# Per-tile fetch of an expert's up weights, with the weights as the standing operand

**Trace summary.** One profiled execution on the slowest core, in us unless ns is written; L12 is line 12 of the kernel. 1 busy time (PEld: TensorE's weight loads), 2 busy tenths in 40 slices (PEclk: granted clock), 3 DMA queues, 4 the chain that ended last, 5 costly groups with the idle time before them and its releaser, 6 DMA issues.

```text
span 1672.4 us, 38633 instructions
## 1 busy us (share of the span) xinstructions
PE 1606.9 (96%) x11269; PEld 1276.6 (76%) x11270; DVE 984.9 (59%) x2782; ACT 918.1 (55%) x2103; POOL 894.1 (53%) x1086
## 2 busy tenths in 40 slices
PE   6999999999999999999999999973999999999997
PEld 2787878787877888788877888862877878787786
DVE  2467777777777777777777777773333333333332
ACT  4566666666666666666666666631434334343432
POOL 6555666566656666566656665512434444443432
PEclk9999999999999999999999999995999999999999
DMA  5000001100100000000110010000111111111110
GB/s 228 10 21 27 20 23 25 28 19 19 28 28 19 19 24 23 28 19 19 28 28 19 19 26 22 11 20 22 34 41 38 42 38 42 38 41 39 35 34 11
DMA packets 46389, 52.42 MB, mean 31 GB/s; under 512 B 24165, under 2 KB 36586, under 8 KB 45952
## 3 DMA queue, kind: packets, MB, share of 16 engines
q1 hardware_dynamic: 34608, 33.01, 7.0%
q0 software_dynamic: 11152, 18.46, 3.8%
q10 hardware_dynamic: 576, 0.27, 0.1%
HBM read 33.49 MB, written 19.68 MB: 32 GB/s over the span
## 4 chain that ended last, share of the span: by engine, by line
PE 92%; POOL 2%; DVE 2%; issue 2%; DMA 2%; ACT 1%; SPq 0%; POOLq 0%; ACTq 0%; DVEq 0%
PE side_ps L845 20%; PE score_ps L906 14%; PE side_ps L875 7%; PE bank L1054 5%; PE bank L1074 5%; PE bank L1078 5%; PE bank L1045 5%; PE score_ps L1045 5%; PE bank L925 5%; PE side_ps L877 3%; PE bank L938 3%; PE side_ps L1064 3%; PE bank L926 2%; PE bank L942 2%; PE bank L850 2%
## 5 line engine op out<-in xcount | busy, mean ns | idle before, releaser
L379 POOL TENSOR_TENSOR sq<-xl 128x374 f32<-128x374 f32 x256 | 205.9, 809 | 232.2 <-ACT xl L481 229.1
L516 ACT ACTIVATE prob<-score_ps,neg_max 128x187 f32<-128x187 f32 x756 | 272.5, 414 | 65.8 <-DVE neg_max L710 61.9
L906 PE MATMUL score_ps<-xnT,qx 128*128 128x187 f32 x1512 | 304.5, 324 | 0.0
L710 DVE TENSOR_REDUCE neg_max<-score_ps 128x2 f32<-128x374 f32 x378 | 206.4, 546 | 156.6 <-PE score_ps L906 149.1
L906 PEld LDWEIGHTS score_ps<-xnT,qx 128*128 128x128 f32 x1512 | 245.9, 190 | 38.6 <-issue 0.6
L447 POOL DMA_INDIRECT z<-row_store,tile_ids x101 | 103.5, 1024 | 269.9 <-DVE h_raw L822 257.6
L845 PE MATMUL side_ps<-sq,w_out_c 128*128 128x374 f32 x496 | 206.1, 497 | 6.4 <-POOL sq L379 6.4
L419 POOL TENSOR_TENSOR z_sum<-z_sum,z 128x374 f32<-128x374 f32 x192 | 185.4, 978 | 43.0 <-ACT z L481 42.0
L481 ACT ACTIVATE xl<-side_ps,b_in_sb 128x374 f32<-128x374 f32 x248 | 142.1, 573 | 118.6 <-PE side_ps L845 113.1
L638 DVE COPY qx<-side_ps 128x384 f32<-128x384 f32 x256 | 142.4, 556 | 107.2 <-PE side_ps L877 97.5
L481 ACT ACTIVATE z<-side_ps,b_out_sb 128x374 f32<-128x374 f32 x248 | 142.5, 574 | 96.6 <-PE side_ps L845 92.6
(11 more groups left out here) (155 smaller groups left out, 3241.5 us busy)
## 6 DMA issues: line engine op xcount, KB each, us to landing
xin<-in_xT SPq DMA_DIRECT2D x32, 374.0 KB, 3.0
row_store<-rows SPq DMA_DIRECT2D x64, 128.0 KB
w_sb<-in_w SPq DMA_DIRECT2D x3, 2048.0 KB, 14.4
row_store<-rows SPq DMA_DIRECT2D x32, 64.0 KB
row_store<-rows SPq DMA_DIRECT2D x32, 59.0 KB
tile_ids<-lists SPq DMA_DIRECT2D x101, 0.5 KB, 2.0
z<-row_store,tile_ids POOLq DMA_INDIRECT x101, 2.8
out_rows<-h_raw,tile_ids POOLq DMA_INDIRECT x101, 2.3
```

Of the source, the lines that this page charges most:

```text
L379: gp.tensor_tensor(sq[i][:, h, :], xl[i][:, h, :], xl[i][:, h, :], ALU.mult).then_inc(s["squared"], 1)
L516: e = act.activation(prob[hp % 2][:, row, half * SECOND:half * SECOND + TOK], scores_in(c, n)[:, t, :], ACT.Exp, bias=neg_max[:, n % 4, t: ...
L710: dve.tensor_reduce(neg_max[:, n % 4, :], scores_in(c, n), AX.X, ALU.max, negate=True)\
L906: v = pe.matmul(out[:, t, :], q, xnT[p][:, half * SECOND:half * SECOND + TOK], start=True, stop=True)
```

**Starting point.**

- time, median of 3 runs: 1672.13 us (1671.18 to 1672.42)
- profiled execution: its own time, and the span of its trace: 1674.19 us, 1672.4 us
- TensorE (PE) busy: 1606.9 us, 96%
- TensorE weight loads (PEld): 1276.6 us, 76%
- VectorE (DVE) busy: 984.9 us, 59%
- ScalarE (ACT) busy: 918.1 us, 55%
- GpSimd (POOL) busy: 894.1 us, 53%
- chain that ended last: PE 92%
- second phase, window 1400 to 1640 us: PE 240.00 of 240.00 us, DVE 80.10, ACT 94.85, POOL 98.84; granted clock 1.00; 38 GB/s

**Reference program.**

```python
h = tok(x)                                  # 64 x 187 tokens of 128 numbers (frames 0 to 373, pooled by 2)
h = h + attn(layernorm(h))
xf = layernorm(h).reshape(-1, 128)          # 11968 tokens
logits = xf @ gate_w.T                      # 8 experts
wts, idx = top_k(logits, 1)                 # one expert a token; its softmax weight is 1
hid = silu(xf @ w1[e].T) * (xf @ w3[e].T)   # 512 inner values, expert e of the token
y = hid @ w2[e].T
y = y + gelu(xf @ sw1.T) @ sw2.T            # shared expert, 512 inner values
out = h + y
```

**Patch.** The up weights of an expert (w1 and w3, 256 KB each) are no longer all loaded at the start. SyncE loads them for each tile into one of four slots (up_w), once the up products of the tile that had the slot are done, and in the same order loads the token lists. In the up products the weights now stand in the array and the transposed rows move, in pieces of 128 inner values, so that the product comes out with the inner values on the partitions. VectorE's product then is the operand that the down product takes: the transposes of the hidden values on TensorE and ScalarE's copy of them are gone, and so are the waits for them. PE's loop body has eight tiles before and after; SyncE's loop has eight tiles too, of both kinds of loads.

```diff
--- before.py
+++ after.py
@@ -67,6 +67,9 @@
 FIRST_FULL, LAST_FULL = 4, PAIRS - 4
 BANKED = 4
 LISTED = 8
+STAGED = 4
+AHEAD = 5
+TURNS = (TILES - LISTED) // LISTED
 
 
 def wait(eng, sem, count):
@@ -139,8 +142,7 @@
         q_sb = sb("q_sb", [128, HEADS, D])
         v_sb = sb("v_sb", [128, HEADS * HD])
         gate_sb = sb("gate_sb", [128, E])
-        w1_sb = sb("w1_sb", [128, E * INNER])
-        w3_sb = sb("w3_sb", [128, E * INNER])
+        up_w = [sb(f"up_w{i}", [128, 2, INNER]) for i in range(STAGED)]
         w2_sb = sb("w2_sb", [128, E * INNER])
         sw1_sb = sb("sw1_sb", [128, INNER])
         sw2_sb = sb("sw2_sb", [128, INNER])
@@ -226,9 +228,9 @@
         got = [z[i][:, :, :].rearrange("p a n -> p (a n)")[:, 0:2 * D] for i in range(BANKED)]
         xgT = [xn[:, i, :] for i in range(2)]
         res = [h_raw[:, i, :] for i in range(2)]
-        half_tanh, gate_u, hidT, *double = (
-            m[:, :, :].rearrange("p a n -> p (a n)")[:, 0:INNER] for m in (*sq, *xl[0:3]))
-        hid, shared = double[0:2], double[2:4]
+        half_tanh, gate_u, *double = (
+            m[:, :, :].rearrange("p a n -> p (a n)")[:, 0:INNER] for m in (*sq, *xl[0:2]))
+        hidT, shared = double[0:2], double[2:4]
 
         bank = [ctx.enter_context(nc.psum_tensor(f"bank{i}", [128, 512], F32)) for i in range(4)]
         score_ps = ctx.enter_context(nc.psum_tensor("score_ps", [128, 1024], F32))
@@ -237,7 +239,7 @@
         mix_ps, b_ps = side_ps[:, 0:512], side_ps[:, 512:1024]
 
         up_ps = (pT0_ps, pT1_ps, score_ps[:, 0:512], score_ps[:, 512:1024])
-        sh_ps, hidT_ps, y_ps = pv_ps, mix_ps, d_ps
+        sh_ps, y_ps = pv_ps, d_ps
 
         def mix_bank(a, u):
 
@@ -281,9 +283,10 @@
             "istop_ok", "chosen_ok", "rank_mm", "place_ok", "placeof_ok", "placef_ok", "placei_ok",
             "next_ok", "ids_stepped", "ids_ok", "scattered",
             "table_step", "table_ok",
-            "up_mm", "sh_mm", "x_tr", "xgT_ok", "tanh_ok", "gelu_ok", "gate_ok", "hid_ok", "hid_tr",
-            "hidT_ok", "down_mm", "res_ok")}
+            "up_mm", "sh_mm", "x_tr", "xgT_ok", "tanh_ok", "gelu_ok", "gate_ok", "hid_ok",
+            "down_mm", "res_ok")}
         ids_in = [sem(f"ids_in{i}") for i in range(LISTED)]
+        up_in = [sem(f"up_in{i}") for i in range(STAGED)]
         got_in = [sem(f"got_in{i}") for i in range(BANKED)]
         stored = [sem(f"stored{i}") for i in range(2)]
 
@@ -297,8 +300,6 @@
             sp.dma_start(q_sb[:, :, :], q_w).then_inc(s["attn_weights"], 16)
             sp.dma_start(v_sb[:, :], v_w).then_inc(s["attn_weights"], 16)
             sp.dma_start(gate_sb[:, :], gate_w).then_inc(s["attn_weights"], 16)
-            sp.dma_start(w1_sb[:, :], w1).then_inc(s["expert_weights"], 16)
-            sp.dma_start(w3_sb[:, :], w3).then_inc(s["expert_weights"], 16)
             sp.dma_start(w2_sb[:, :], w2).then_inc(s["expert_weights"], 16)
             sp.dma_start(sw1_sb[:, :], sw1).then_inc(s["shared_weights"], 16)
             sp.dma_start(sw2_sb[:, :], sw2).then_inc(s["shared_weights"], 16)
@@ -335,7 +336,33 @@
                 place_t = sp.value_load(tab_row[0:1, bass.ds(t, 1)], min_val=0, max_val=(E + 1) * CAP_TILES - 1)
                 sp.dma_start(tile_ids[n][:, :], lists[bass.ds(place_t * 128, 128), :]).then_inc(ids_in[n], 16)
 
-            tiles(sp, load_ids, ready=lambda: sp.wait_ge(s["table_ok"], 4))
+            def stage(t, slot):
+
+                wait_apart(sp, s["up_mm"], (t - STAGED + 1) * 2, s["table_ok"])
+                w = sp.value_load(tab_w[0:1, bass.ds(t, 1)], min_val=0, max_val=(E - 1) * INNER)
+                for i, w_up in enumerate((w1, w3)):
+                    sp.dma_start(up_w[slot][:, i, :], w_up[:, bass.ds(w, INNER)]).then_inc(up_in[slot], 16)
+
+            for t in range(AHEAD):
+                load_ids(t, t, 0)
+                if t == 0:
+                    sp.wait_ge(s["table_ok"], 2)
+                if t < STAGED:
+                    stage(t, t)
+            sp.wait_ge(s["table_ok"], 4)
+            for t in range(STAGED, LISTED - AHEAD + STAGED):
+                stage(t, t % STAGED)
+                load_ids(t + AHEAD - STAGED, t + AHEAD - STAGED, 0)
+            first = LISTED - AHEAD + STAGED
+            with sp.Fori(0, TURNS) as turn:
+                for n in range(LISTED):
+                    stage(turn * LISTED + (first + n), (first + n) % STAGED)
+                    load_ids(turn * LISTED + (LISTED + n), n, turn + 1)
+            for t in range(first + TURNS * LISTED, TILES):
+                stage(t, t % STAGED)
+                u = t + AHEAD - STAGED
+                if u < TILES:
+                    load_ids(u, u % LISTED, u // LISTED)
 
             for par in range(2):
                 sp.wait_ge(stored[par], 16 * ((TILES + 1 - par) // 2))
@@ -553,9 +580,6 @@
 
             def step2(t, n, turn):
                 activate(t + 1, n + 1)
-                wait(act, s["hid_tr"], t + 1)
-                wait(act, s["down_mm"], t)
-                act.activation(hidT[:, :], hidT_ps[:, :], ACT.Copy).then_inc(s["hidT_ok"], 1)
                 activate_shared(t + 1, n + 1)
                 xgT_copy(t + 2, n)
 
@@ -810,8 +834,8 @@
                    .then_inc(s["gate_ok"], 1)
                 wait(dve, s["gate_ok"], t + 1)
                 wait(dve, s["up_mm"], t * 2 + 2)
-                wait(dve, s["hid_tr"], t - 1)
-                dve.scalar_tensor_tensor(hid[n % 2][:, :], gate_u[:, :], 0.5, up_ps[2 + n % 2][:, :], ALU.mult, ALU.mult)\
+                wait(dve, s["down_mm"], t - 1)
+                dve.scalar_tensor_tensor(hidT[n % 2][:, :], gate_u[:, :], 0.5, up_ps[2 + n % 2][:, :], ALU.mult, ALU.mult)\
                    .then_inc(s["hid_ok"], 1)
 
             def step2(t, n, turn):
@@ -1021,7 +1045,7 @@
             iterations(pe, step)
 
 
-            pe.wait_ge(s["expert_weights"], 48)
+            pe.wait_ge(s["expert_weights"], 16)
             pe.wait_ge(s["shared_weights"], 32)
             pe.wait_ge(s["table_ok"], 4)
 
@@ -1034,17 +1058,19 @@
                     wait(pe, s["xgT_ok"], t)
                     pe.transpose(b_ps[:, 0:128], got[n % BANKED][:, 0:D], ident[:, :]).then_inc(s["x_tr"], 1)
 
-            def up(t, n):
+            def up(t, n, turn):
 
                 if not has(t):
                     return
-                w = expert(t)
                 wait(pe, s["xgT_ok"], t + 1)
                 wait(pe, s["hid_ok"], t - 1)
-                for i, w_sb in enumerate((w1_sb, w3_sb)):
-                    pe.matmul(up_ps[2 * i + n % 2][:, :], xgT[n % 2][:, :], w_sb[:, bass.ds(w, INNER)],
-                              start=True, stop=True).then_inc(s["up_mm"], 1)
-                return w
+                slot = n % STAGED
+                pe.wait_ge(up_in[slot], (turn * (LISTED // STAGED) + n // STAGED + 1) * 32)
+                for i in range(2):
+                    for c in range(NC):
+                        m = pe.matmul(up_ps[2 * i + n % 2][:, c * 128:c * 128 + 128],
+                                      up_w[slot][:, i, c * 128:c * 128 + 128], xgT[n % 2][:, :], start=True, stop=True)
+                    m.then_inc(s["up_mm"], 1)
 
             def up_shared(t, n):
                 if not has(t):
@@ -1056,32 +1082,23 @@
                 m.then_inc(s["sh_mm"], 1)
 
             def step2(t, n, turn):
-                nonlocal w_held
-                w, w_held = w_held, up(t + 1, n + 1)
-                wait(pe, s["hid_ok"], t + 1)
-                wait_apart(pe, s["hidT_ok"], t, s["table_ok"])
-                for c in range(NC):
-                    tr = pe.transpose(hidT_ps[:, c * 128:c * 128 + 128], hid[n % 2][:, c * 128:c * 128 + 128],
-                                      ident[:, :])
-                tr.then_inc(s["hid_tr"], 1)
+                w = expert(t)
+                up(t + 1, n + 1, turn)
                 up_shared(t + 1, n + 1)
                 rows_T(t + 2, n + 2, turn)
-                if n == 0:
-                    w = expert(t)
                 wait(pe, s["gelu_ok"], t + 1)
                 wait(pe, s["res_ok"], t)
                 for c in range(NC):
                     pe.matmul(y_ps[:, 0:D], shared[n % 2][:, c * 128:c * 128 + 128],
                               sw2_sb[:, c * 128:c * 128 + 128], start=(c == 0), stop=False)
-                wait(pe, s["hidT_ok"], t + 1)
+                wait(pe, s["hid_ok"], t + 1)
                 for c in range(NC):
-                    m = pe.matmul(y_ps[:, 0:D], hidT[:, c * 128:c * 128 + 128],
+                    m = pe.matmul(y_ps[:, 0:D], hidT[n % 2][:, c * 128:c * 128 + 128],
                                   w2_sb[:, bass.ds(w + c * 128, 128)], start=False, stop=(c == NC - 1))
                 m.then_inc(s["down_mm"], 1)
 
             rows_T(0, 0, 0)
-            w_held = None
-            up(0, 0)
+            up(0, 0, 0)
             up_shared(0, 0)
             rows_T(1, 1, 0)
             tiles(pe, step2)
```

**After the run.** New time over old: 0.9775, so faster.

The changed kernel takes 1634.8 us, the median of 4 runs (1633.17 to 1635.0), against 1672.18 us before (4 runs, 1671.18 to 1672.42). The ratio is 0.9775, 95% interval 0.9758 to 0.9792. The span of the profiled execution went from 1672.4 to 1633.3 us. These two spans differ by 39.1 us and the medians by 37.4 us, since the profiled execution of the kernel before took 1674.19 us, 2 us more than its median.

The account below looks back on a forecast made before the run. TensorE, never pausing in the second phase, bounds each tile: -0.44 us transposes and +0.06 us up products give -0.38 us a tile, a 4.57 us period, -38 us over 101 tiles. Forecast 1634 us, between 1629 and 1646.

Parts of the forecast that it names:

- Removed: the transposes, 0.44 us a tile: Second phase, each tile: dropping four transposes of the hidden values frees TensorE for 0.44 us, all of it on the path.
- Removed: ScalarE's copy, counted as nothing: Second phase, each tile: ScalarE's copy of the transposed hidden values goes, but is not on the path, so saves nothing.
- Added: eight products of 128 columns instead of two of 512, 0.06 us: Up products of each tile: 1.78 us in the new form against 1.72 us, so 0.06 us is added.
- Added: the fetch, said to be hidden: Second phase: 512 KB of weights a tile need about 1.35 us of every 4.57; gathers keep about 3.2 us of slack.
- Where the second phase begins: its first tile may start 1 us later: Start of the second phase: its first tile may start 1 us later.
- The loads left out at the start: little: Kernel start: without 4 MB of loads, nothing that TensorE waited for comes much earlier.
- The rival that did not come: Second phase: weight transfers delay gathers or lists past their slack; 0.7 us wait a tile gives about 1705 us; slower 0.05.

**Why the prediction was right, and where a term of it was off.**

**The main cause.** After the first tiles of the second phase TensorE has no idle time in it, before or after (but for 0.5 us at the very end of the changed kernel), so a tile costs the sum of what TensorE does in it. The change took 0.44 us of transposes out of each tile and added 0.06 us to the up products. The mean period went from 4.955 to 4.576 us, and 98 of the 101 tiles account for 37.1 of the 39.1 us by which the two profiled spans differ (the medians differ by 37.4 us). Two runs show it: with four transposes for each tile put back into the changed kernel, on constant data and with nobody waiting for them, the period rose by 0.437 us and the time stood at 1.0046 of the kernel before; with the fetch taken out and the rest of the change kept (all tiles then use the first expert's up weights, loaded at the start), period and time stayed (4.576 us, ratio 0.9771 against 0.9775). The prediction had a period of 4.57 us and 1634 us in all; 1634.8 us were measured.

**Removed: the transposes, 0.44 us a tile.** Right. The prediction read this as the distance between the starts of the transposes and of the operation after them. The row itself says 0.60 us for the four, and one record lasts 273 ns on average, as the line of the kernel before says (count | busy us, mean ns | idle):

```profile
L1064 PE MATMUL side_ps<-ident,sq 128*128 128x128 f32 x204 | 30.6, 273 | 0.0
```

With either of these the sum would have been too large, since the records overlap: the next operation starts 0.44 us after the first transpose, when the 0.60 us have not passed. The Trainium skill, in "TensorE: Matmul & The Clock Gate", Part 4 on the PE-mode transpose, gives about 275 ns for a transpose of 128x128 in one kernel's context (bf16). The record's 273 ns agrees with it, but in a stream the price here is 0.44 / 4 = 0.11 us each. The same section says that the fast clock does not engage for transposes; here, among products, the granted clock is 1.00, 2.4 GHz, from 1200 to 1600 us both before and after, and no run here has a long stretch of transposes alone.

**Removed: ScalarE's copy, counted as nothing.** Right. ScalarE lost 60.3 us of work and the 98 tiles shortened by 37.1 us, which is what TensorE's own terms give.

**Added: eight products of 128 columns instead of two of 512, 0.06 us.** Right. They were priced from the four products of the same form that the shared expert already had, 0.89 us, and take 1.78 us. The up products now have 16 weight-load records a tile where they had 4, but the loads run beside the products: from 1200 to 1400 us the weight loads (PEld) are busy 200.00 of 200 us after and 159.29 before, and the products still follow each other 0.89 us for four. Before, then after (us, busy PE, PEld, DVE, ACT, POOL; granted clock, share and GB/s of the transfers):

```profile
1200.00:1400.00 200.00, 200.00 (x1334) 159.29 (x1333) 67.64 (x122) 79.41 (x162) 82.99 (x82) 1.00 0.15 40
...
1200.00:1400.00 200.00, 200.00 (x1795) 200.00 (x1794) 72.92 (x131) 59.96 (x132) 90.27 (x89) 1.00 0.52 158
```

The change of form was not measured by itself, but what it must cost follows: 0.437 us for the transposes less 0.379 us of shorter period leave 0.058 us.

**Added: the fetch, said to be hidden.** Right in its outcome, too low in its size. The prediction put a tile's 512 KB at 1.35 us of the transfer engines, by the rate of the start of the kernel (387 GB/s), where most of the bytes are loads of 2 MB with rows of 16 KB. The fetch is of 256 KB pieces with rows of 2 KB. Its queue took 1.75 us a tile, 45.90 MB in 38.3% of 400 us, 300 GB/s; the token lists in the same queue held 1.4% when they were alone in it, so the weights took about 1.7 us. That the size of rows or pieces made it slower is likely and not shown: no run changed it. The Trainium skill, in "DMA: Bandwidth & Descriptors", section Bandwidth, has 425 GB/s for 16 MB and 341 GB/s for 1 MB, measured in another way; the direction agrees with the trace, that smaller transfers run slower (300 GB/s here against 387). The error cost nothing because the gathers of rows had 3 us of slack (3.2 in the prediction): issued at 1452.53 in the tile shown, due at 1458.36, landed in 2.8 us. Even with every piece fetched twice, 87% of the transfer engines' time taken and gathers landing in 3.2 us, the 98 tiles took the same 448.43 us, and with two slots for the weights instead of four too.

**Where the second phase begins: its first tile may start 1 us later, the prediction said.** Half of that is in the traces. From the last pair's choice of experts to the first up products it took 1157.81 - 1137.13 = 20.68 us before and 1157.04 - 1135.86 = 21.18 us after, 0.50 us more. Without the fetch it was 20.75 us, and in the other three kernels with a fetch 21.75 us (four transposes more), 22.37 us (two slots) and 22.79 us (every piece fetched twice). Each is one execution, and part of the differences among them arises before the first weights are asked for, so the size is uncertain. Up to the third tile (tile 2) the shorter tiles make up for it: 31.96 us before, 31.55 us after, 31.03 us without the fetch; not so with every piece fetched twice, 35.88 us.

**The loads left out at the start: little, the prediction said.** The first phase of the profiled execution was 1.27 us shorter. With the loads put back it ended at 1136.20 us, only 0.34 us later than in the changed kernel, and three kernels without the loads ended it at 1137.65, 1138.23 and 1139.32 us, later than the kernel before (1137.13); these four ran on another chip, on which the kernel before took 1674.94 us. So the 1.27 us are within what the first phase varies by from run to run, and no cause for them is shown. No term of the prediction's sum has them, and that the total came within 1 us of 1634 us is in part luck; the 0.38 us a tile are not.

**The rival that did not come.** Transfers of weights delaying gathers or lists past their slack would have shown as waits in front of TensorE's operations. In the second phase of the changed kernel, after its first tiles, TensorE waits once, 0.5 us, at its very end.

What was not tried is the fetch with the old orientation, so the fetch and the new form of the up products were separated from one side only.

**What to carry to other kernels.**

Where an engine follows itself without idle time, price a change by the distance between the starts of its operations, and take the price of a new form from an operation of the same form that the kernel already has. An orientation of a product that brings its result out the way the next product takes it saves the transposes in full, at 0.11 us for each 128x128 here, while the many more weight loads cost only 0.06 us a tile. Traffic that was asked for early was free inside the tiles here, up to 87% of the transfer engines' time, because every transfer still landed before it was due. Price its share from transfers of its own form where the trace has some (300 GB/s here, not the 387 of the large loads), and look at the first tiles of a stage, where nothing is ahead yet: with every piece fetched twice, tile 2 began 3.5 us later after the first list load (1175.20 - 1154.34 = 20.86 us against 1167.41 - 1150.08 = 17.33 us), part of it at the lower clock after a wait.

**What the runs showed of the hardware.**

The weight-load row of TensorE can be busy the whole time (200.00 of 200 us, 192 ns a record) without slowing products of 128x128 by 128 columns: each leaves two records, and eight records take 0.89 us, as they did where the row was busy 159.29 of 200 us. At 87% of the transfer engines' time, 271 GB/s in total, a gather of 128 rows landed only 0.4 us later than at 51% (3.2 against 2.8 us); at 15%, before the change, it was 2.8 us too. After a wait of TensorE of 1.42 us the granted clock was 0.76 over the next 7 us, and eight products took 3.40 us in place of 1.89 us.
